# Cross-attention and low-rank FFN: new load order, identity turns in TensorE's gaps, and another hand-over between the phases

**Profiler page.** The page is one execution under the profiler, slowest core; times in us unless marked ns, Lnnn a source line. Parts: engine busy times, 40 slices in busy tenths (PEclk is TensorE's granted clock), DMA queues, the critical chain, the costliest instruction groups (busy, mean ns, idle before and its releaser), DMA issues. The chain is left out here.

```text
span 1075.3 us, 20742 instructions
## 1 busy us (share of the span) xinstructions
PE 1013.4 (94%) x7950; PEld 773.1 (72%) x7950; DVE 626.1 (58%) x1719; ACT 680.1 (63%) x1353; POOL 492.5 (46%) x411
## 2 busy tenths in 40 slices
PE   5899999999999999999999999999677899999998
PEld 4677777777777777777777777776455677777776
DVE  4545565556655655655665566546464676776654
ACT  3456666665766666676666667565554667777675
POOL 1144675585567557656665765666640100000000
PEclk9899999999999999999999999999778999999999
DMA  6300110201111020111102011002405256455446
GB/s 237 116 2 1 41 41 31 88 2 51 69 41 40 31 89 2 50 70 41 40 31 89 2 52 68 2 1 89 129 11 165 60 157 151 133 134 123 94 91 137
DMA packets 42148, 75.27 MB, mean 70 GB/s; under 512 B 5953, under 2 KB 6465, under 8 KB 41922
## 3 DMA queue, kind: packets, MB, share of 16 engines
q1 hardware_dynamic: 37826, 65.56, 18.8%
q0 software_dynamic: 4224, 8.39, 4.7%
HBM read 57.16 MB, written 16.78 MB: 69 GB/s over the span
## 5 line engine op out<-in xcount | busy, mean ns | idle before, releaser
L691 DVE CUSTOM_DVE_ANT_0 score_ps<-score_ps,causal_add 128x128 f32<-128x128 f32 (+3 forms) x512 | 234.3, 526 | 99.2 <-PE score_ps L913 98.6
L553 ACT ACTIVATE turned<-ring 128x512 f32<-128x512 f32 (+1 forms) x256 | 135.7, 568 | 215.2 <-PE ring L920 215.1
L468 POOL TENSOR_TENSOR fold<-probs 128x1024 f32<-128x1024 f32 (+1 forms) x126 | 178.8, 1430 | 165.9 <-ACT probs L563 165.9
L563 ACT ACTIVATE probs<-score_ps,shift 128x128 f32<-128x128 f32 (+3 forms) x512 | 234.3, 552 | 4.4 <-DVE shift L691 3.3
L920 PE MATMUL ring<-ident,probs 128*128 128x128 f32 x1280 | 184.1, 281 | 7.1 <-DVE xnT L676 3.9
L920 PEld LDWEIGHTS ring<-ident,probs 128*128 128x128 f32 x1280 | 144.0, 142 | 45.0 <-issue 19.9
L468 POOL TENSOR_TENSOR fold<-fold 128x512 f32<-128x512 f32 (+1 forms) x94 | 137.6, 1464 | 7.0
L682 DVE COPY turned<-ring 128x512 f32<-128x512 f32 (+1 forms) x96 | 62.0, 646 | 118.0 <-PE ring L920 116.5
L1192 DVE TENSOR_TENSOR hT<-gelu,hT 128x512 fp32r<-128x512 f32 x128 | 87.9, 690 | 70.0 <-ACT hT L1179 69.8
L1172 ACT ACTIVATE gelu<-psf,b1c 128x512 f32<-128x512 f32 x128 | 88.2, 689 | 48.8 <-PE psf L1302 44.9
L913 PE MATMUL score_ps<-k,q 32*128 32x512 f32 (+3 forms) x1024 | 98.0, 475 | 13.7 <-ACT probs L563 10.5
(11 more groups left out here) (122 smaller groups left out, 1365.5 us busy)
## 6 DMA issues: line engine op xcount, KB each, us to landing
vc<-in_ctx_dram SPq DMA_DIRECT2D x8, 1024.0 KB, 5.1
xbuf<-in_x_dram SPq DMA_DIRECT2D x8, 1024.0 KB, 5.3
xres<-in_x_dram SPq DMA_DIRECT2D x8, 1024.0 KB, 5.0
x_scratch<-xres SPq DMA_DIRECT2D x32, 256.0 KB, 2.0
vc<-x_scratch SPq DMA_DIRECT2D x32, 256.0 KB, 8.9
y<-in_L_ffn_b_dram SPq DMA_DIRECT2D x8, 1024.0 KB, 10.1
y<-x_scratch POOLq DMA_DIRECT2D x8, 1024.0 KB, 9.1
out_dram<-result SPq DMA_DIRECT2D x32, 256.0 KB, 2.1
```

Source lines behind the costliest of these rows:

```text
L468: pool.tensor_tensor(out, in0, in1, ALU.add).then_inc(done, 1)
L553: nc.scalar.activation(turned[:, (slot - 1) % 2, j, 0:width], bank(kind, ("t", slot, j))[:, 0:width], ACT.Copy).then_inc(leaves(kind, ("t" ...
L563: done = nc.scalar.activation(probs[:, par, h, c0:c1], score_ps[:, h, c0:c1], ACT.Exp, scale=-1.0, bias=shift[:, par, h, i:i + 1])
L691: done = nc.vector.tensor_tensor_reduce(out=score_ps[:, h, c0:c1], in0=score_ps[:, h, c0:c1], in1=causal_add[:, S - (c1 - c0):S], scale=1. ...
```

**Timings so far.**

| | before |
|---|---|
| median of three runs | 1077.05 us |
| the profiled execution | 1077.2 us, span 1075.3 us |
| TensorE busy | 1013.4 us, 94% |
| ScalarE busy | 680.1 us, 63% |
| VectorE busy | 626.1 us, 58% |
| GpSimd busy | 492.5 us, 46% |
| mean granted TensorE clock | 0.978 |

**Computes.**

```python
# x, ctx: (8, 512, 512) f32; D=512, 16 heads of 32, FF=2048, rank 128
def attn(q, kv):                       # Wq, Wk, Wv, Wo: (512, 512)
    qh, kh, vh = (split_heads(t @ W.T + b) for t, W, b in ((q, Wq, bq), (kv, Wk, bk), (kv, Wv, bv)))
    s = einsum('bhqd,bhkd->bhqk', qh, kh) / sqrt(32)
    s = where(tril(ones((S, S))), s, -inf)
    return merge_heads(softmax(s) @ vh) @ Wo.T + bo

x = x + attn(layernorm(x), ctx)
h = gelu((layernorm(x) @ U1) @ V1 + b1)      # 512 -> 128 -> 2048
x = x + (h @ U2) @ V2 + b2                   # 2048 -> 128 -> 512
```

**Change tried.** At the start, x is loaded ahead of ctx, and Wq and Wk ahead of the biases; ScalarE instead of VectorE normalises the first batch; q 0 is made before k 0; Wo is turned and split as a filler of the first group (keys "w"), and the rows of bv after its second unit. TensorE turns the identity into unused or claimed PSUM at several places: in the prologue (10, 16 and 8), 15 in each unit of groups 2 and 3 of the last batch, and 14 and 13 at the head of the FFN. The residual x + bo is no longer made by GpSimd: a DMA writes bo and a second one from GpSimd's queue accumulates x. The FFN weights are converted in ten chunks beside the units of the last batch. In the tail the output product is cut by groups of heads (`output_part`) and goes to the score banks; the attention block no longer waits for the last stores of x1, whose readers in the FFN do.

```diff
+        self.xres = sb("xres", [P, NT, D])                 # Kept
...
+        ff_chunks = [(i, kept.v1[:, :, c * S:(c + 1) * S], kept.v1_raw[:, c * S:(c + 1) * S]) for i, c in ((0, 0), (0, 1), (0, 2), (0, 3))]
+        ff_chunks += [(1, kept.u2[:, :, c * NT:(c + 1) * NT, :], kept.u2_raw[:, c * NT:(c + 1) * NT, :]) for c in range(NF // NT)]
+        ff_chunks += [(2, kept.u1, kept.u1_raw[:, :, :]), (3, kept.v2, kept.v2_raw[:, :])]
+        FF_SLOT = 4
...
-        AHEAD = keys("c") + [("k", 0)] + keys("x") + [("q", 0)]
+        AHEAD = keys("c") + keys("x") + [("d", 0), ("q", 0), ("k", 0), ("d", 1)]
+        IDLE = {0: 16, 1: 8}
...                                                         # made_in
-                    return keys("V") + [("K", 1), ("Q", 1)]
+                    return keys("V") + [("K", 1), ("Q", 1)] + keys("w")
...
-                return []
+                return [("d", g * UNITS + u) for u in range(UNITS)]
...
-            return 4 if key[0] in "cx" else NK * len(TERMS)
+            return 4 if key[0] in "cxw" else 15 if key[0] == "d" else NK * len(TERMS)
...
-        WEIGHTS = ((wkT, probs[:, 0, :, :]), (wqT, probs[:, 1, :, :]), (wvT, vc[:, 1, :, :]), (woT, turned[:, 0, :, :]))
+        WEIGHTS = ((wqT, probs[:, 0, :, :]), (wkT, probs[:, 1, :, :]), (wvT, vc[:, 1, :, :]), (woT, xres[:, :, :]))
...                                                         # sync
+            def set_residual():
+                sp.dma_start(xres[:, :, :], bo_all[:, :].unsqueeze(1).to_broadcast([P, NT, D])).then_inc(xres_set, 16)
...
+            load_tokens(xbuf[:, :, :], x, 0, x_loaded)
             load_tokens(vc[:, 0, :, :], ctx_in, 0, ctx_loaded)
-            load_weight(0, Wk)
-            load_tokens(xbuf[:, :, :], x, 0, x_loaded)
+            load_weight(0, Wq)
+            load_weight(1, Wk)
             for b_, c in ((bq, bqc), (bk, bkc), (bv, bvc)):
...
-            load_weight(1, Wq)
...
-            store_x1(B - 1, B - 1, "last", "tail")
-            sp.wait_ge(x1_stored, 16 * NT * B)
+            store_x1(B - 1, lambda t: (tail_left, t + 1))
...                                                         # gpsimd
-                    if g == (2 if kind == "last" else 3):
-                        pool.wait_ge(xres_loaded, b * 16 + 16)
-                        pool.wait_ge(*has_left(0, "first", ("bo", 0)))
-                        for t in range(NT):
-                            pool.tensor_tensor(xres[:, t, :], xres[:, t, :], bo_all[:, :], ALU.add).then_inc(residual_ready, 1)
+                    if g == 3:
+                        pool.wait_ge(xres_set, b * 16 + 16)
+                        pool.dma_start(xres[:, :, :], x[bass.ds(b, 1), :, :].rearrange("a (t p) d -> p (a t) d", p=P),
+                                       accum_op=ALU.add).then_inc(residual_ready, 16)
...                                                         # scalar
-            for t in range(NT):
+            for t in range(2):
+                token_hi(None, "ahead", "c", t)
+            normalise(0, range(NT))
+            for t in range(2, NT):
                 token_hi(None, "ahead", "c", t)
             weight_hi(0)
-            act.wait_ge(small_loaded, 48)
-            biased(None, "ahead", "k", 0)
             for t in range(NT):
                 token_hi(None, "ahead", "x", t)
             weight_hi(1)
             act.wait_ge(bq_ready, 1)
             biased(None, "ahead", "q", 0)
             weight_hi(2)
-            weight_hi(3)
...
+            act.wait_ge(small_loaded, 48)
+            biased(None, "ahead", "k", 0)
...                                                         # step of ScalarE
+                    if kind == "last" and slot >= FF_SLOT:
+                        ff_hi(slot - FF_SLOT)
...                                                         # tail of ScalarE
+            for n in range(SLOTS - FF_SLOT, len(ff_chunks)):
+                ff_hi(n)
             spread_out(B - 1, "last", NG, B * NG)
...                                                         # prologue of VectorE
-            for t in range(NT):
-                token_lo(None, "ahead", "c", t)
             dve.wait_ge(x_loaded, 16)
             for t in range(NT):
                 tile_stats(t)
             mean_and_variance(0)
+            for t in range(NT):
+                token_lo(None, "ahead", "c", t)
             weight_lo(0)
-            normalise(0)
...                                                         # tail of VectorE, behind the spread of rden
+            dve.wait_ge(rstd_done, B + 1)
+            for t in range(NT):
+                nc.vector.tensor_scalar(kept.xn[:, t, :], kept.xa[:, t, :], mv[:, t, 0:1], rstd[:, t:t + 1],
+                                        ALU.subtract, ALU.mult).then_inc(normed, 1)
+            for n in range(SLOTS - FF_SLOT - 1, len(ff_chunks)):
+                ff_lo(n)
...                                                         # tensor
+            def busy(kind, key, first, end, n, b=None):
+                ps = bank(kind, key)
+                if first == 0:
+                    claim(b, kind, key)
+                for i in range(first, end):
+                    done = nc.tensor.transpose(ps[:, 0:P], ident[:, :], ident[:, :])
...
+            def output_part(t, groups):
+                cols = slice(t * P, t * P + P)
+                for k in groups:
+                    for i, j in TERMS:
+                        done = nc.tensor.matmul(score_ps[:, t, :], attnT[:, i, k, cols], woT[:, j, k, :], start=(k == 0 and (i, j) == TERMS[0]),
+                                                stop=(k == NG - 1 and (i, j) == TERMS[-1]))
...                                                         # prologue of TensorE
+            for _ in range(10):
+                nc.tensor.transpose(out_ps[:, 0:P], ident[:, :], ident[:, :])
             weight(0)
-            weight(1)
-            pe.wait_ge(w_split, NK)
-            whole(None, "ahead", ("k", 0))
             for t in range(NT):
...
-            pe.wait_ge(w_split, 2 * NK)
+            weight(1)
+            busy("ahead", ("d", 0), 0, IDLE[0], IDLE[0])
+            pe.wait_ge(w_split, NK)
             whole(None, "ahead", ("q", 0))
             weight(2)
-            weight(3)
-            pe.wait_ge(w_split, 4 * NK)
+            pe.wait_ge(w_split, 2 * NK)
+            whole(None, "ahead", ("k", 0))
+            busy("ahead", ("d", 1), 0, IDLE[1], IDLE[1])
+            pe.wait_ge(w_split, 3 * NK)
...                                                         # tail of TensorE
+            pe.wait_ge(attn_ready, B * NG - 1)
+            for t in range(2):
+                output_part(t, range(NG - 1))
             spread_denominators(b, kind, NG, B * NG)
             wait_left(b, kind, [("t", SLOTS, j) for j in range(turns(LAST_UNIT))])
             weigh(NG - 1, 2, 1, half).then_inc(av_done, 1)
+            for t in range(2, NT):
+                output_part(t, range(NG - 1))
             for t in range(NT):
-                whole(b, kind, ("tail", t))
+                pe.wait_ge(attn_ready, B * NG + t)
+                output_part(t, [NG - 1]).then_inc(tail_ready, 1)
...                                                         # FFN: first_product(None, 0); first batch
+                    if j is None:
+                        idle(14)
                     pe.wait_ge(evacuated, use(j, ("x", NT - 1)) + 1)
...
+                if j == 0:
+                    idle(13)
                 pe.wait_ge(evacuated, use(j - 1 if j else None, "p") + 1)
```

More of the change, by code:

```diff
@@ L108, in attention_phase @@
         xbuf = sb("xbuf", [P, NT, D])
-        xres = sb("xres", [P, NT, D])
+        xres = kept.xres
         attn = sb("attn", [P, S])
@@ L150, in attention_phase @@
         x_loaded = sem("x_loaded")
-        xres_loaded = sem("xres_loaded")
+        xres_set = sem("xres_set")
+        tail_ready = sem("tail_ready")
+        tail_left = sem("tail_left")
         ctx_loaded = sem("ctx_loaded")
@@ L176, in attention_phase @@
         residual_ready = sem("residual_ready")
-        x1_stored = sem("x1_stored")
+        x1_stored = kept.x1_stored
         CONSTS = 4
@@ L228, in pieces @@
         def pieces(kind, g, u, half):
-            work = [(key, n, 1 if key[0] in "cx" else 2) for key in made_in(kind, g) for n in range(matmuls(key))]
+            work = [(key, n, 1 if key[0] in "cxdw" else 2) for key in made_in(kind, g) for n in range(matmuls(key))]
             total = sum(w for _, _, w in work)
@@ L277, in in_step @@
             if kind == "last":
-                for key in [("t", SLOTS, j) for j in range(turns(LAST_UNIT))] + [("m", NG)] + keys("tail"):
+                for key in [("t", SLOTS, j) for j in range(turns(LAST_UNIT))] + [("m", NG)]:
                     events += [("claim", key), ("end", key)]
@@ L349, in splits @@
             def splits(l):
-                return sum(u[0] in "cx" for u in l)
+                return sum(u[0] in "cxw" for u in l)
```

(85 more changed lines are left out.)

33 lines of the change are left out of this document (13 added, 20 removed).

**Effect.** The edit saved 2.3% of the run time.

The kernel after took 1051.81 us (median of four runs, 1050.95 to 1052.96) against 1077.37 us (median of four runs of the kernel before, 1073.28 to 1077.74), so it is 25.6 us faster by the medians. The ratio of the means is 0.9772, with a 95% interval of 0.9745 to 0.9798. The profiled executions are 1077.2 us (span 1075.3) and 1050.95 us (span 1049.1).

A forecast was written before the change was run, and what follows sets the result against it. TensorE, 94% busy, was taken to bound most of the span, with gains only at the two ends. Start 8, hand-over 8.5, FFN's start 2 and last batch 1 sum to 19.5 us off 1077.05: 1057.5 us, range 1050 to 1066.

The forecast's parts named there:

- The start, 10 us less two for Wo: Up to the first scores: earlier loads and ScalarE's normalisation give 10 us; Wo's turns cost about 2 later; net 8 us.
- The hand-over, 8.5 us: Between attention and FFN: output matmuls moved into a wait, a kept-up clock and no store wait give about 8.5 us.
- The moved matmuls: Hand-over: eighteen of the 48 output matmuls move into TensorE's 4.47 us wait for the denominators, about 4.8 us off.
- The clock: Hand-over: granted clock of 0.76 before; kept up by the identity turns, it gives 2 us more.
- The wait for the stores: End of the hand-over: next phase began 3.2 us after the last output matmul; without this wait some 2 us go.
- The 1 us that VectorE might give back: Hand-over: VectorE normalises and splits weights ahead of the last attention tiles, which may lose 1 us.
- The FFN's head, 2 us: The FFN's start, at a granted clock of 0.69 before, gains 2 us.
- The last batch, 1 us: Last attention batch: identity turns use idle time left by the chain through ScalarE's exponentials; 1 us gained from the clock.
- nothing waits for GpSimd: Attention batches: GpSimd loses four residual additions per batch to a DMA, but nothing waited for it there; no gain counted.
- The middle batches and the rest of the FFN, nothing: Middle attention batches give TensorE no gap the change could fill; the sum has no term for them or the later FFN.
- The feared way to the other side: Last and middle batches: turns, weight conversion and accumulating DMA cost 3 us a batch, giving 1083 us; slower had chance 0.02.

**Why the prediction held, and where it was short.**

The forecast was 1057.5 us (1050 to 1066), 19.5 us less; measured were 1051.81 us, 25.6 us less. That is inside the range by only 1.8 us: two of its five terms were too small, and none was too large to make up for it. The main cause of the gain is the hand-over between the phases (10.40 us), where output matmuls now run in TensorE's waits; then come the start (8.4 us net), the last batch (5.1 us) and the FFN's head (1.9 us).

- **The start, 10 us less two for Wo.** Right. The first scores moved from 40.81 to 31.36 us (9.45), the first unit gained 0.91, and the turning of Wo in the first group gave back 1.96: 8.4 us. The cause is that x and the weights arrive and are normalised and split earlier: Wq's load is issued at 1.77 us instead of 8.87, the q product starts 6.28 us sooner and runs 2.31 us shorter at full clock. With all but four of the prologue's identity turns taken out the scores began at 30.09 us, with the q product again at full clock (3.02 us), so the turns did not make this gain; they cost 1.27 us in that execution. Which part the load order, ScalarE's normalisation and the removal of Wo each have was not tried.

- **The hand-over, 8.5 us.** This is the time from the start of the last unit to the FFN: 33.69 us before, 23.29 after. The forecast's parts add up to 7.8 us, or 8.8 if VectorE gives nothing back; measured were 10.40. With the 48 output matmuls put back behind the last attention tiles, and the wait for the stores back, it took 33.99 us.
  - The moved matmuls were right: 4.8 us forecast, 4.37 measured for the 18 that run while VectorE makes the denominators. What the forecast left out is the wait for the last attention tiles, 1.24 us: the closing run now starts with 18 further matmuls that do not need them. The denominators are also ready 0.75 us sooner.
  - The clock was right in size and wrong in its cause. It was to give 2 us, kept up by the identity turns, and about 2.4 us can be read: 1.22 in the 48 output matmuls, 1.2 in the turns and the weighing ahead of them. But in three kernels without the last batch's turns the hand-over took 22.87, 22.89 and 23.97 us at clocks of 1.00, 1.00 and 0.93, and with all the turns and the output matmuls behind the attention tiles it took 33.99 us at 0.85. The moved output matmuls kept the clock up. So the term came out near its size for another reason than the forecast's, and that is luck.
  - The wait for the stores was worth 1.6 us, near the 2 us forecast.
  - The 1 us that VectorE might give back did not come: its normalisation and splits (780.49 to 784.12 us) now stand ahead of the last attention tiles, but TensorE has other output matmuls to run meanwhile.

- **The FFN's head, 2 us.** Right in size: 10.54 to 8.60 us, at a granted clock of 1.00 instead of 0.68. Without the turns placed there it took 8.65 us, so they have no part; TensorE now arrives from a busy hand-over. With the longer hand-over of 33.99 us ahead of it and the turns in place it also took 8.6 us at 1.00. Whether it would without them was not tried.

- **The last batch, 1 us.** This step failed: it took the waits between the last batch's units as the chain through ScalarE's exponentials, which the identity turns could only fill, and gave GpSimd's additions no part in this batch. Measured were 5.11 us, between the start of the seventh unit and that of the last (35.08 to 29.97). Two faults were on top of each other.
  - The clock. After waits of 1.7 to 2.6 us in each unit it had fallen, to a mean of 0.62 from 764 us on and 0.50 from 773; with the turns alone taken out of the kernel after, these units took 34.00 us at a mean clock of 0.85.
  - The late load. GpSimd's four residual additions, 4.96 us of work behind a load of x that came late, held up its folds, for which ScalarE waited 1.13 us and VectorE 6.98. With these additions put back just as late, and the turns kept, the units took 38.19 us, and 36.08 with neither cure. Put back 6 us earlier, with the turns, they took 30.77, which is 0.80 more than after. So lateness is the cost, not the additions, and the gain needed both cures. The lateness went by two parts of the change: the accumulating DMA, and the FFN weights' loads, moved ahead of the stores of x1. The second part alone, with the additions kept, is the case of the 30.77 us.
  - That nothing waits for GpSimd was true of the middle batches, where the additions came and went without a trace (0.15 us in 706).

- **The middle batches and the rest of the FFN, nothing.** Right: 0.25 and 0.1 us. The feared way to the other side, three microseconds a batch lost to the accumulating DMA, the weight conversion and the turns, is not there.

The Trainium skill, "TensorE: Matmul & The Clock Gate", section "What's actually happening", says that the throttled clock is the default and activity releases it. The trace agrees: 0.50 after the waits of the hand-over before (795.2 to 799.0 us), 1.00 throughout with them filled. The identity turns that do nothing else earned their keep only in the last batch; elsewhere the real work was activity enough.

The Trainium skill, "GPSIMD Engine Reference", section "4.1 Engine selection", puts two-input elementwise work at about twice VectorE's time on GpSimd. The trace agrees: 1.27 us for a fold of 128x512 against 0.69 us for VectorE's subtraction of that size. That alone made no delay here; the late load did.

**What to carry to other kernels.**

Read the clock and the waits of each stretch apart from the whole: 26 us lay in a span where TensorE was 94% busy, and nearly all of it in the first 41 us and in the 80 us around the hand-over between the phases. Fill a wait with real work before filling it with idle turns. Turns paid here where nothing real was left (2.4 to 4.0 us for the 90 of the last batch); they cost 2.1 us where the late additions had starved TensorE and the clock had already fallen, as they then stood ahead of work that was waiting. An engine with room on average can still sit on the path where a late load holds it in order ahead of work that others need: look for its idle time just ahead of the job, and ask when the load was issued.

**What the runs showed of the hardware.**

Waits of 1.7 to 2.6 us that recur in each unit can lose the full clock, and where it falls is not fixed. In the kernel after without the last batch's turns the waits were 2.62, 1.72 and 2.33 us in successive units, and the clock was at 0.87 and 0.74 in some stretches and back at 1.00 in others of the same execution. In the kernel before, the same three waits left it at 1.00 until 764 us.

The start has two lengths. In the kernels with an unchanged prologue the first scores came at 31.4 to 31.6 us or at 33.0 to 33.1 us. In the three of the longer kind TensorE stood still for 2.3 us from about 16.9 us on (1.4 to 1.8 us in the shorter kind), and the clock fell in spite of the prologue's identity turns, as the windows of the kernel without turns in the last batch show:

```profile
18.00:21.00 3.00, 1.83 (x9) 1.83 (x10) 2.36 (x5) 1.29 (x3) 0.00 (x0) 0.68 0.81 300
21.00:24.00 3.00, 3.00 (x23) 3.00 (x22) 2.70 (x5) 2.28 (x4) 0.00 (x0) 0.75 0.73 255
```

The wait alone does not decide it: with most of the prologue's turns taken out, a wait of 2.33 us in the same place left the clock at 1.00:

```profile
18.00:21.00 3.00, 1.68 (x15) 1.68 (x16) 2.82 (x6) 1.83 (x5) 0.00 (x0) 1.00 0.88 328
```

The four executions of the kernel after fall into two pairs 1.7 us apart (1050.95 and 1051.00, 1052.62 and 1052.96), which fits that step, though only the profile of the first was read.
